# Spreading the reciprocals of an attention's denominators: through HBM and on GpSimd, or as 0/1 products on TensorE and VectorE

## The chip, the cores and the metric

One core of one Trainium2 chip runs the whole program. The metric is device time in microseconds (us), the median of several runs. Before the change it is 2108.87 us (three runs, 2107.6 to 2109.93).

## The reference

`x` has 32 batches of 512 tokens with 256 channels in float32. One pre-norm layer is computed:

```
x = x + attention(layernorm(x))          # 16 heads of 16 channels, rotary q and k, ALiBi bias
x = x + layernorm(x) @ W.T + b + (layernorm(x) @ V_r) @ C.T

attention: w = softmax(q k^T / 4 + bias);  out = (w @ v) @ proj_w.T + proj_b
```

The softmax is not normalised where the exponentials are taken. `v` has a 17th column of ones per head, so the product with the exponentials gives numerators (16 rows) and a denominator (1 row). The change is about how numerators are divided by denominators: for each batch 16 heads x 512 tokens of denominators, each valid for 16 channels.

## The kernel before

All five engines run their own hand-ordered program over the same clock of *slots*. A slot is one head: the scores of head `n` are made in slot `n`, their exponentials in slot `n+11` (`T_LAG`), the product with `v` in slot `n+12` (`PV_LAG`). A batch is 16 slots, and its other work (layer norm, projections, feed-forward) is laid into slots at fixed distances from its first head: `batch_at(slot, k)` is true in slot 16b+k. A slot has two halves; `due(half, begin, counts)` gives TensorE's pieces of such work by half. In this text halves are counted from the slot of a batch boundary: half 0 and half 1 are slot 16m, half -1 the second half of the slot before, half -4 the first half of slot 16m-2. Nothing but semaphores ties the engines together: each walks its own list in order and waits where a value is missing.

**TensorE** (`tensor_program`, L521 to L584). Every half has two `max_scores` (L436), two `exp_scores` (L446) and 32 small products with `v` (L459). Between them lies one extra piece that uses the one spare bank of PSUM, `ps_misc`: a QK chunk (L400, `QK`; 16 matmuls for a piece of 2 quarters, 8 for a piece of 1), a V, projection or feed-forward piece (L413), transposes (L387), the transposes of the row maxima (`max_rows`, L469, in half 1 of every eighth slot) or one of the two halves of `spread_denominators` (L478, 32 matmuls each, `DEN`, halves -1 and 0).

**The denominators of a batch b.** ACT copies a group's result from PSUM to `o_sb` (L902); SP moves its denominator rows to `den` and its numerators to `num` (L1106, L1108). VectorE takes reciprocals in place in two pieces, in slots 16b+29 and 16b+30 (`denominators`, L668), that is in halves -5 and -4 before boundary 16(b+2). TensorE multiplies `den` by the 0/1 matrix `spread_den`, which repeats each reciprocal over the 16 channels of its head. VectorE multiplies the result in PSUM by `num` into `attn_t` (`divide`, L676). The projection of batch b reads `attn_t` from half 2 on (`PROJ`, half 66 = slot 16b+33), and waits for `attn_done`.

**GpSimd** (L987 to L1043) in slot order: `split_max` for the row maxima first in every eighth slot (L965, L967; `max_rows` on TensorE waits for its `max_split`); layer norm 1 in slot 16m; layer norm 2; then the rotation of a QK chunk (`chunk_rotated`, L1006 and L1008, waits for ACT's copy `raw`, L820); `ROTATE` puts the rotation of the fourth chunk of a batch into slot 16m-1, the last before the boundary.

**SP** issues nearly all DMAs in the order of its own list (L1077 to L1139). In slot 16m it waits for `attn_done` of the batch before it overwrites `den` and `num`, then sends the rotated halves (`swapped`, L1118). Its wait for a semaphore stops everything behind it on SP.

**The last QK chunk** (`QK[3]`) has counts (2, 1, 1): it takes halves -4, -3 and -2, and ACT copies it to `raw` in half -2, the first half of slot 16m-1.

Around the end of the last batch TensorE has no work for a while, and dummy products (`keep_busy`, L519) are issued there.

Of the kernel before, what the change touches and what calls it, by code (L numbers as in the profile page):

```python
# [6 lines left out]
F32 = mybir.dt.float32  # L7
F32R = mybir.dt.float32r
# [33 lines left out]
T_LAG, PV_LAG = 11, 12  # L42


QK = ((-24, (2, 1, 1)), (-21, (1, 1, 1, 1)), (-10, (2, 2)), (-4, (2, 1, 1)))
V = ((-8, (2, 2)), (-6, (2, 2)))
PROJ = ((66, (2, 2)), (68, (2, 2)))
FFN = ((82, (2, 2)), (84, (2, 2)))
XT, DEN, X2T = (-26, -25), (63, 64), (79, 80)

ROTATE = (-11, -9, -4, -1)
FIRST_SLOT = -21
# [4 lines left out]
def shape_constants():  # L57

    f = np.float32
    inv_freq = (f(1.0) / np.power(f(10000.0), np.arange(0, D, 2, dtype=f) / f(D))).astype(f)  # L60
    freqs = (np.arange(N, dtype=f)[:, None] * inv_freq[None, :]).astype(f)
    sin, cos = np.sin(freqs.astype(np.float64)).astype(f), np.cos(freqs.astype(np.float64)).astype(f)


    def rows(first, second):
        a = np.stack([first.T, second.T], 0)
        return np.broadcast_to(a[None, :, :, None, :], (2, 2, D // 2, PAIRS, N)).reshape(P, N).astype(f)

    q = np.arange(P, dtype=f)[:, None]
    before = np.minimum(np.arange(P, dtype=f)[None, :] - q, 0).astype(f)  # L70
    diag = np.minimum(q - np.arange(P, dtype=f)[None, :], 0).astype(f)


    pos = np.arange(N, dtype=f)
    qpat, kpat = np.zeros((D, N), f), np.zeros((D, N), f)
    pick = np.zeros((D, 2), f)
    r = 0
    for j in range(T - 1):
        later, mine = (pos >= (j + 1) * P).astype(f), (pos // P == j).astype(f)
        for qrow, krow in ((later * (pos - j * P), -mine), (later, mine * (pos - j * P))):  # L80
            for part in range(2):
                qpat[r], kpat[r], pick[r, part] = qrow, krow, 1
                r += 1
    assert r == BIAS_ROWS

    kpat[BIAS_ROWS:], pick[BIAS_ROWS:, 0] = -1, 1

    def spread(a):  # L90
        return np.broadcast_to(a[None, :, None, :], (2, D, PAIRS, a.shape[-1])).reshape(P, -1)

    of_head = np.zeros((2, D, PAIRS, 2 * PAIRS + 1), f)
    for i in range(PAIRS):
        for r in range(2):
            of_head[r, :BIAS_ROWS, i, 2 * i + r] = 1
    of_head[:, BIAS_ROWS:, :, 2 * PAIRS] = 1
    of_head = of_head.reshape(P, -1)


    spread_den = np.zeros((G, T, HG, KC, T, 2, D, HG), f)
    for g in range(G):
        for t in range(T):
            for i in range(HG):
                spread_den[g, t, i, g // 2, t, g % 2, :, i] = 1
    spread_den = spread_den.reshape(T * H, KC * T * P)

    return {"spread_den": spread_den, "rope_cos": rows(cos, cos), "rope_sin": rows(sin, -sin), "before": before, "diag": diag,
            "qpat": np.concatenate([qpat, qpat], 0), "kpat": spread(kpat).astype(f), "pick": np.concatenate([spread(pick), of_head], 1).astype(f), "ident": np.eye(P, dtype=f)}


def layer(nc, x, qkv_w, proj_w, proj_b, slopes, w, wb, v_r, c_r, consts, out):
    ctx = ExitStack()
    with ctx:
        def sb(name, shape, dt=F32):
            return ctx.enter_context(nc.sbuf_tensor(name, shape, dt))
# [4 lines left out]
        def sem(name):  # L121
# [14 lines left out]
        minus_half = sb("minus_half", [P, T])  # L136
        eps = sb("eps", [P, T])
        ones = sb("ones", [P, 1])
        spread_den = sb("spread_den", [P, KC, T, P])
        no_max = spread_den[T * H:T * H + M_ROWS, 0, :, :].rearrange("x t p -> x (t p)")  # L140
        slope_of_row = sb("slope_of_row", [P, 2])


# [15 lines left out]
        v_one = sb("v_one", [P, 2, T, H, D + 1])  # L159
        row_max = sb("row_max", [P, 2, T, 8])  # L160
        max2 = sb("max2", [P, T, 2 * 8])
        max_t = sb("max_t", [2 * 8, N], F32R)
        junk = sb("junk", [P, 2, N], mybir.dt.bfloat16)
        pt = sb("pt", [P, 2, T, N])
        o_sb = sb("o_sb", [P, HG, P])
        den = sb("den", [P, P])
        num = sb("num", [P, KC, N])
        attn_t = sb("attn_t", [P, KC, N])
        x_res = sb("x_res", [P, T, C])
        x1 = sb("x1", [P, T, C])  # L170
        x_hat2 = x_res

        ps_s = ps("ps_s", [P, 2, N])
        ps_t = ps("ps_t", [P, T, N])
# [49 lines left out]
        num_placed = sem("num_placed")  # L224
        den_placed = sem("den_placed")
        den_done = sem("den_done")
        attn_done = sem("attn_done")
        res_loaded = sem("res_loaded")
        res_biased = sem("res_biased")
# [43 lines left out]
        tables = [  # L273
            (rope_cos[:, :], consts["rope_cos"]), (rope_sin[:, :], consts["rope_sin"]),
            (before, consts["before"]), (behind, consts["diag"]),
            (spread_den[0:T * H, :, :, :].rearrange("p a b c -> p (a b c)"), consts["spread_den"]),
            (proj_bias[:, :], proj_b.partition_broadcast(P)),
            (ffn_bias[:, :], wb.partition_broadcast(P)),
        ]
# [7 lines left out]
        def bank_of(kind, b, u):  # L287
            if b < NB - 1 or u == 0:
                return "misc"
            return {"den": "s0", "proj": "s1", "x2t": "s0", "ffn": "s1"}.get(kind, "misc")  # L290

        def bank_at(kind, b, u):
            bank = bank_of(kind, b, u)
# [70 lines left out]
        def tensor_program():  # L364
# [104 lines left out]
                    ins = pe.transpose(bank[0:2 * 8, t * P:(t + 1) * P], max2[:, t, :], ident[:, :])  # L469
                misc_filled(ins, ("max", hb), max_turned, hb + 1)  # L470

            def spread_denominators(b, kc):
                bank = misc_bank("den", b, kc)
                if kc == 0:
                    pe.wait_ge(den_done, 2 * b + 2)
                for t in range(T):
                    for q in range(QUARTERS):
                        ins = pe.matmul(bank[q * QUARTER:(q + 1) * QUARTER, t * P:(t + 1) * P],  # L478
                                        spread_den[:, kc, t, q * QUARTER:(q + 1) * QUARTER], den[:, :],
                                        start=True, stop=True, skip_group_check=True)  # L480
                misc_filled(ins, ("den", b, kc), attn_done, KC * b + kc + 1)

            def turn_weights():

                pe.wait_ge(weights_loaded, 16 * len(weights))
# [36 lines left out]
            for slot in range(FIRST_SLOT, END_SLOT):  # L522
# [15 lines left out]
                for half in range(2):  # L538
# [29 lines left out]
                    for kc in range(KC):  # L568
                        b, quarters = due(now, XT[kc])
                        if b is not None:  # L570
                            turn_tokens("xt", b, kc, x_hat, xhat_done, b + 1, xt_done)
                            if b == 0:
                                turn_factors(kc)
                        b, quarters = due(now, X2T[kc])
                        if b is not None:
                            turn_tokens("x2t", b, kc, x_hat2, xhat_done2, b + 1 + (b == NB - 1), x2t_done)
                        b, quarters = due(now, DEN[kc])
                        if b is not None:
                            spread_denominators(b, kc)
                    if hb is not None and half == 1:  # L580
                        max_rows(hb)
                    if nv is not None:
# [3 lines left out]
        def vector_program():  # L586
# [76 lines left out]
            def denominators(b, half):  # L663

                if half == 0:
                    dve.wait_ge(den_placed, 16 * G * (b + 1))
                mine = slice(half * HALF, (half + 1) * HALF)
                dve.reciprocal(den[0:T * H, mine], den[0:T * H, mine]).then_inc(den_done, 1)  # L668

            def divide(b, kc):  # L670
                dve.wait_ge(misc_full, full_at["den", b, kc])
                if kc == 0:
                    dve.wait_ge(num_placed, 16 * T * G * (b + 1))
                    if b:
                        dve.wait_ge(x1_done, 2 * b)
                dve.tensor_tensor(attn_t[:, kc, :], bank_at("den", b, kc), num[:, kc, :], ALU.mult).then_inc(attn_done, 1)  # L676

            def add_linear(kind, b, u, dst, other, other_ready, done):
                dve.wait_ge(misc_full, full_at[kind, b, u])
# [4 lines left out]
                dve.tensor_tensor(dst[:, two, :], bank.rearrange("p (t c) -> p t c", t=2),  # L684
                                  other[:, two, :], ALU.add).then_inc(done, 1)

            dve.memset(spread_den[T * H:P, :, :, :], 0.0)
            dve.memset(den[T * H:P, :], 0.0)
            dve.memset(alibi[:, 0:U_W // 2], 0.0).then_inc(cleared, 1)
            dve.wait_ge(rows_loaded, 16 * len(rows))  # L690
            slope_parts()
# [36 lines left out]
            for slot in range(FIRST_SLOT, END_SLOT):  # L728
                n, nt = head_at(slot, 0), head_at(slot, T_LAG)
                for half in range(2):  # L730
# [7 lines left out]
                        if b is not None and half == 1 - part:  # L738
                            denominators(b, part)
                    now = 2 * slot + half  # L740
                    for kc in range(KC):
                        b = complete_at(now, DEN[kc])
                        if b is not None:
                            divide(b, kc)
                    for u in range(2):
                        b = complete_at(now, *PROJ[u])
                        if b is not None:
# [161 lines left out]
        def pool_program():  # L909
# [48 lines left out]
            def split_max(hb):  # L958
# [7 lines left out]
                pool.wait_ge(max_high, hb + 1)  # L966
                pool.tensor_tensor(dst[:, :, :, 1, :], src, dst[:, :, :, 0, :], ALU.subtract).then_inc(max_split, 1)  # L967

            pool.memset(minus_half[:, :], -0.5)
            pool.memset(eps[:, :], C * EPS)  # L970
            pool.memset(ones[:, :], 1.0).then_inc(constants, 1)
# [15 lines left out]
            for slot in range(FIRST_SLOT, END_SLOT):  # L987
# [8 lines left out]
                b = batch_at(slot, 37)  # L996
                if b is not None:
                    normalise2(b)
                cc = chunk_rotated(slot)
                if cc is not None:  # L1000
                    hb, q_or_k = divmod(cc, 2)
# [43 lines left out]
        def sync_program():  # L1045
# [11 lines left out]
            def clear_max(b):  # L1057
                zeros = no_max.rearrange("x (o n) -> x o n", o=1).broadcast_to([M_ROWS, KC * PAIRS, N])
                for r in range(2):
                    row = r * HALF + M_ROW  # L1060
                    dst = at[row:(r + 1) * HALF:STEP, b % 2, :, :, 0, :].bitcast(F32)
                    sp.dma_start(dst.rearrange("x f i n -> x (f i) n"), zeros).then_inc(max_cleared, 16)

            def place_fourth_rows(f, buf, placed):
                fourth = at[BIAS_ROW::STEP, :, :, :, :, :].bitcast(F32)
                sp.wait_ge(rows_done, f + 1)
# [12 lines left out]
            for slot in range(FIRST_SLOT, END_SLOT):  # L1079
# [21 lines left out]
                if gg is not None:  # L1101
# [5 lines left out]
                    for t in range(T):  # L1107
                        sp.dma_start(num[(g % 2) * HALF:(g % 2 + 1) * HALF, g // 2, t * P:(t + 1) * P],  # L1108
                                     o_sb[32 * t:32 * t + D, :, :]).then_inc(num_placed, 16)
                hb = half_at(slot, -8)  # L1110
                if hb is not None:
                    sp.wait_ge(turned_done, 2 * hb + 2)
# [63 lines left out]
```

## Time and profile before

| what | value |
|---|---|
| median of three runs | 2108.87 us |
| span of the profiled execution | 2108.7 us |
| PE, DVE, ACT, POOL busy | 98%, 88%, 72%, 61% |
| mean granted TensorE clock | 0.989 |
| mean of the 16 DMA engines' queue 1 | 35.5% |

The page gives no other time of the profiled execution; its span is 0.2 us off the median of the runs. Names: PE is TensorE, PEld its weight loads, DVE VectorE, ACT ScalarE, POOL GpSimd, SPq the issuing of DMAs by SyncE. L436 is line 436. The busy share of PE is not its use at peak, since matmuls are pipelined.

### The profile page before, as it was taken

To read this page: it belongs to the slowest core of one execution; us is meant where nothing else is said; L and a number is where in the kernel's file an instruction comes from. 1 tells how busy PE (TensorE), PEld (TensorE's weight loads), DVE (VectorE), ACT (ScalarE), POOL (GpSimd) and SP (SyncE) were. 2 spreads that over 40 slices of the span, in tenths; PEclk is the share of its full clock that TensorE was granted. 3 is DMA by queue.
4 is the path that set the end of the run, shared out by engine and by line. 5 is a ranking of instruction groups with operands and counts; after the bars stand their busy time and mean duration, and the time that the engine had idled before them with its cause. 6 is when DMAs were issued, how large, how long until landed. Compare 5 with 4: busy or idle time off the path is not lost.

```text
span 2108.7 us, 81949 instructions
## 1 busy us (share of the span) xinstructions
PE 2074.9 (98%) x33596; PEld 1193.3 (57%) x33596; DVE 1855.8 (88%) x5459; ACT 1513.9 (72%) x2562; POOL 1296.4 (61%) x1093
## 2 busy tenths in 40 slices
PE   6999999999999999999999999999999999999998
PEld 3455555555555555555555555555555555555554
DVE  7899998988998998999898999998999999999972
ACT  2377777777777777787777777777777777777664
POOL 6357566667565667666666666666766666766512
PEclk8699999999999999999999999999999999999999
DMA  5343333433333433334333334334333334333311
GB/s 156 92 115 102 87 112 105 112 116 104 94 103 107 114 113 105 96 101 124 94 113 109 100 97 121 104 105 123 101 86 115 104 109 121 102 95 104 97 51 39
DMA packets 158935, 218.78 MB, mean 104 GB/s; under 512 B 19072, under 2 KB 104960, under 8 KB 158560
## 3 DMA queue, kind: packets, MB, share of 16 engines
q1 hardware_dynamic: 157280, 211.44, 35.5%
q8 instruction: 265, 4.34, 0.9%
q10 hardware_dynamic: 1280, 2.10, 0.3%
q14 instruction: 110, 0.90, 0.1%
HBM read 36.52 MB, written 16.78 MB: 25 GB/s over the span
## 4 chain that ended last, share of the span: by engine, by line
PE 91%; DVE 1%; ACT 1%; issue 1%; POOL 0%; DVEq 0%
PE ps_s L436 30%; PE ps_o L459 21%; PE ps_misc L413 18%; PE ps_misc L400 12%; PE ps_misc L387 3%; PE ps_misc L478 3%; PE ps_t L446 2%; PE ps_misc L469 2%; DVE junk L648 1%; ACT pt L840 0%; PE ps_t L519 0%; ACT x_res L788 0%; ACT x_res L783 0%; DVE x_hat L684 0%; DVE x_res L633 0%
## 5 line engine op out<-in xcount | busy, mean ns | idle before, releaser
L648 DVE CUSTOM_DVE_ANT_0 junk<-ps_s,alibi 128x512 bf16<-128x512 f32 x2004 | 1302.7, 687 | 185.7 <-PE ps_s L436 153.6
L840 ACT ACTIVATE pt<-ps_t 128x1024 f32<-128x1024 f32 x1024 | 1049.6, 1025 | 450.5 <-DVE ps_t L661 441.4
L446 PE MATMUL ps_t<-at 64*128 64x512 f32 x2048 | 762.2, 451 | 2.3 <-ACT pt L840 2.0
L436 PE MATMUL ps_s<-at 64*128 64x512 f32 x2004 | 757.7, 454 | 3.6 <-DVE row_max L648 2.8
L459 PE MATMUL ps_o<-pt,v_one 128*17 128x128 f32 x16384 | 637.4, 273 | 1.4 <-ACT pt L840 1.3
L459 PEld LDWEIGHTS ps_o<-pt,v_one 128*17 128x17 f32 x16384 | 441.1, 98 | 184.2 <-issue 46.0
L436 PEld LDWEIGHTS ps_s<-at 64*128 64x128 f32 x2004 | 325.6, 184 | 240.9 <-DVE row_max L648 133.4
L661 DVE TENSOR_TENSOR ps_t<-ps_t,diag 128x256 f32<-128x256 f32 x1024 | 435.5, 425 | 14.5 <-PE ps_t L446 14.4
L1006 POOL TENSOR_TENSOR rope_b<-raw,rope_sin 128x512 f32<-128x512 f32 x128 | 164.5, 1285 | 327.3 <-ACT raw L820 323.6
L1022 POOL TENSOR_TENSOR halves<-rope_a,swapped 128x512 fp32r<-128x512 f32 x126 | 159.3, 1287 | 322.8 <-DMA swapped<-rope_b 322.8
L446 PEld LDWEIGHTS ps_t<-at 64*128 64x128 f32 x2048 | 328.1, 184 | 13.9 <-ACT pt L840 8.7
L400 PE MATMUL ps_misc<-xt,wqkv_t 128*32 128x256 f32 x4096 | 304.2, 394 | 2.0 <-ACT v_one L796 0.7
L400 PEld LDWEIGHTS ps_misc<-xt,wqkv_t 128*32 128x32 f32 x4096 | 95.5, 109 | 144.0 <-issue 88.3
L648 DVE DVE_READ_ACCUMULATOR2_ANT row_max<- 128x1 f32 x2048 | 169.8, 83 | 0.0
L1008 POOL TENSOR_TENSOR rope_a<-raw,rope_cos 128x512 f32<-128x512 f32 x128 | 165.0, 1289 | 0.0
L1029 POOL TENSOR_TENSOR halves<-rope_a,halves 128x512 fp32r<-128x512 f32 x126 | 159.8, 1293 | 0.0
L1025 POOL TENSOR_TENSOR rope_a<-rope_a,swapped 128x512 f32<-128x512 f32 x126 | 159.3, 1289 | 0.0
L413 PE MATMUL ps_misc<-wqkv_t,xt 128*32 128x256 f32 x2048 | 137.2, 386 | 2.2 <-DVE ps_o L714 1.5
L413 PE MATMUL ps_misc<-proj_t,attn_t 128*32 128x256 f32 x2016 | 134.7, 385 | 1.2 <-DVE attn_t L676 1.2
L413 PE MATMUL ps_misc<-ffn_t,x_in 128*32 128x256 f32 x2016 | 134.7, 385 | 0.1
L820 ACT COPY raw<-ps_misc 128x512 f32<-128x512 f32 x128 | 74.5, 582 | 39.4 <-PE ps_misc L400 34.2
L413 PEld LDWEIGHTS ps_misc<-wqkv_t,xt 128*32 128x32 f32 x2048 | 53.8, 109 | 71.5 <-issue 23.2
(105 smaller groups left out, 1801.0 us busy)
## 6 DMA issues: line engine op xcount, KB each, us to landing
at<-halves SPq DMA_DIRECT2D x192, 512.0 KB, 4.0
swapped<-rope_b SPq DMA_DIRECT2D x256, 128.0 KB, 2.6
x_in<-in_L_attn_x_dram SPq DMA_DIRECT2D x32, 512.0 KB, 5.2
num<-o_sb SPq DMA_DIRECT2D x512, 32.0 KB
x_res<-in_L_attn_x_dram SPq DMA_DIRECT2D x32, 512.0 KB, 4.3
out_dram<-x_hat SPq DMA_DIRECT2D x32, 512.0 KB, 5.8
at<-spread_den SPq DMA_DIRECT2D x60, 64.0 KB
at<-max_t ACTq DMA_DIRECT2D x128, 16.0 KB
```

The costliest lines, as they stand in the source:

```text
L400: ins = pe.matmul(bank[q * QUARTER:(q + 1) * QUARTER, columns], wqkv_t[:, kc, col:col + QUARTER], xt[:, kc, columns], start=(kc == 0), sto ...
L413: ins = pe.matmul(bank[q * QUARTER:(q + 1) * QUARTER, part * C:(part + 1) * C], src[:, kc, tok:tok + QUARTER], weight[:, kc, :], start=(kc ...
L436: pe.matmul(scores_bank(n, t), operand(n, 0)[:, t * P:(t + 1) * P], operand(n, 1), start=True, stop=True).then_inc(s_done, 1)
L446: pe.matmul(ps_t[:, j, :], operand(n, 1)[:, j * P:(j + 1) * P], operand(n, 0), start=True, stop=True).then_inc(t_done, 1)
L459: ins = pe.matmul(ps_o[32 * t:32 * t + D + 1, hh, :], v_one[:, b % 2, j, h, :], pt[:, h % 2, j, t * P:(t + 1) * P], start=(j == 0), stop=( ...
L648: dve.tensor_tensor_reduce(unused, scores_bank(n, t), alibi[:, off:off + N], 1.0, LOWEST, ALU.add, ALU.max, row_max[:, hb % 2, t, hh:hh + ...
L661: dve.tensor_tensor(blocks, blocks, table, ALU.add).then_inc(diag_done, 1)
L840: act.activation(pt[:, h % 2, 2 * pair:2 * pair + 2, :], ps_t[:, 2 * pair:2 * pair + 2, :], ACT.Exp).then_inc(exp_done, 1)
L1006: pool.tensor_tensor(rope_b[:, q_or_k, :], raw[:, :], rope_sin[:, :], ALU.mult) \
L1008: pool.tensor_tensor(rope_a[:, q_or_k, :], raw[:, :], rope_cos[:, :], ALU.mult) \
L1022: pool.tensor_tensor(halves[:, s, 0, :], rope_a[:, s, :], swapped[:, s, :], ALU.add) \
L1029: pool.tensor_tensor(halves[:, s, 1, :], rope_a[:, s, :], halves[:, s, 0, :].bitcast(F32), ALU.subtract).then_inc(low_done, 1)
```

## The change

- `spread_den`, its 0/1 table and the 64 matmuls per batch (`DEN`) are gone from TensorE, and VectorE's `divide` with them.
- In slot 16b+30, behind everything else of that slot but the moving of `swapped` and `at`, SP waits for both reciprocals, writes them with four DMAs to a tensor in HBM, waits until all four have landed, and reads them back with four DMAs, each row repeated over 16 partitions, into a new tile `spread`.
- In slot 16b+31 GpSimd waits for all four and multiplies `spread` by `num` in two instructions. They stand ahead of the rotation of the fourth QK chunk in the same slot.
- The last QK chunk is cut (1, 1, 1, 1): halves -4 to -1, and ACT's copy of it moves to half -1, the second half of slot 16m-1.
- `no_max` and `max_t` share a new tile `turned`; at the end of the last batch the denominators no longer use the bank `s0`.

```diff
-QK = ((-24, (2, 1, 1)), (-21, (1, 1, 1, 1)), (-10, (2, 2)), (-4, (2, 1, 1)))
+QK = ((-24, (2, 1, 1)), (-21, (1, 1, 1, 1)), (-10, (2, 2)), (-4, (1, 1, 1, 1)))
-XT, DEN, X2T = (-26, -25), (63, 64), (79, 80)
+XT, X2T = (-26, -25), (79, 80)
+SPREAD_SLOT, DIVIDE_SLOT = 30, 31
...
+        recip_dram = nc.dram_tensor("recip_dram", (NB, H, N), F32).ap()
...
-                        b, quarters = due(now, DEN[kc])
-                        if b is not None:
-                            spread_denominators(b, kc)
...
-                    for kc in range(KC):
-                        b = complete_at(now, DEN[kc])
-                        if b is not None:
-                            divide(b, kc)
...
+            def divide(b, kc):
+                if kc == 0:
+                    pool.wait_ge(num_placed, 16 * T * G * (b + 1))
+                    pool.wait_ge(spread_placed, 16 * G * (b + 1))
+                    if b:
+                        pool.wait_ge(x1_done, 2 * b)
+                pool.tensor_tensor(attn_t[:, kc, :], spread[:, kc, :], num[:, kc, :], ALU.mult).then_inc(attn_done, 1)
...
                     normalise2(b)
+                b = batch_at(slot, DIVIDE_SLOT)
+                if b is not None:
+                    for kc in range(KC):
+                        divide(b, kc)
                 cc = chunk_rotated(slot)
...
+            def park_denominators(b):
+
+                sp.wait_ge(den_done, 2 * b + 2)
+                for g in range(G):
+                    dst = recip_dram[b, HG * g:HG * (g + 1), :].rearrange("i (t q) -> t i q", t=T)
+                    sp.dma_start(dst, den[g * T * HG:(g + 1) * T * HG, :]).then_inc(den_parked, 16)
+
+            def spread_denominators(b):
+
+                sp.wait_ge(den_parked, 16 * G * (b + 1))
+                if b:
+                    sp.wait_ge(attn_done, KC * b)
+                for g in range(G):
+                    src = recip_dram[b, HG * g:HG * (g + 1), :].rearrange("(o i) q -> o i q", o=1).broadcast_to([D, HG, N])
+                    sp.dma_start(spread[(g % 2) * HALF:(g % 2 + 1) * HALF, g // 2, :], src).then_inc(spread_placed, 16)
...
+                b = batch_at(slot, SPREAD_SLOT)
+                if b is not None:
+                    park_denominators(b)
+                    spread_denominators(b)
```

## Rows read from the trace of the kernel before

**Rows 1.** Busy time by stretch: stretch, its length, then PE, PEld, DVE, ACT, POOL, PEclk, DMA.

```profile
150.00:2000.00 1850.00, 1849.51 (x30881) 1072.93 (x30869) 1673.89 (x4951) 1387.33 (x2348) 1187.53 (x997) 1.00 0.38 106
```

**Rows 2.** The view of line 1042, which runs once per batch: duration, first and last start.

```profile
L1042 POOL TENSOR_TENSOR x_res<-x_res,proj_bias x32: 2373/2394/2431, 146.9 to 2076.5; 128x1024 f32<-128x1024 f32 x32
```

**Rows 3.** Timeline of PE around one batch boundary: start, duration, line, tiles.

```profile
1031.92 0.50 PE L436 MATMUL ps_s<-at 64*128 64x512 f32 x1
...
1034.02 0.50 PE L436 MATMUL ps_s<-at 64*128 64x512 f32 x1
...
1035.73 0.50 PE L436 MATMUL ps_s<-at 64*128 64x512 f32 x1
...
1037.80 0.49 PE L436 MATMUL ps_s<-at 64*128 64x512 f32 x1
...
1040.04 0.50 PE L436 MATMUL ps_s<-at 64*128 64x512 f32 x1
...
1042.15 0.50 PE L436 MATMUL ps_s<-at 64*128 64x512 f32 x1
...
1042.82 0.60 PE L469 MATMUL ps_misc<-ident,max 128*16 128x128 f32 x4
```

**Rows 4.** Timeline of DVE, same stretch.

```profile
1034.16 0.54 DVE L668 RECIPROCAL den<-den 64x64 f32<-64x64 f32 x1
...
1039.74 0.69 DVE L676 TENSOR_TENSOR attn_t<-ps_misc,num 128x512 f32<-128x512 f32 x1
```

**Rows 5.** Timeline of POOL, same stretch; in brackets idle time and what ended it.

```profile
1038.44 1.28 POOL L1006 TENSOR_TENSOR rope_b<-raw,rope_sin 128x512 f32<-128x512 f32 x1 [8.87 <-ACT raw L820]
...
1040.92 0.25 POOL L965 TENSOR_TENSOR max<-row_max,ones 128x32 fp32r<-128x32 f32 x1
1041.24 0.25 POOL L967 TENSOR_TENSOR max<-row_max,max 128x32 f32<-128x32 f32 x1
```

**Rows 6.** Timeline of SP: four DMAs issued in a row, twice.

```profile
1043.24 2.51 SPq L1108 DMA_DIRECT2D num<-o_sb  x4
1045.85 3.44 SPq L1118 DMA_DIRECT2D swapped<-rope_b  x4
```

**Rows 7.** Timeline of the end of the program, SP, DVE and PEld.

```profile
2083.03 0.59 SPq L1106 DMA_DIRECT2D den<-o_sb  x1
...
2084.81 0.96 DVE L668 RECIPROCAL den<-den 64x64 f32<-64x64 f32 x2 [4.25 <-DMA den<-o_sb]
...
2089.01 1.48 PEld L413 LDWEIGHTS ps_misc<-proj_t,attn_t 128*32 128x32 f32 x32 [1.41 <-DVE attn_t L676]
```

**Rows 8.** SP's waits: the last store, from issue's end to landing, total, times, longest.

```profile
SPq L1140 <- DMA out_dram<-x_hat: 2.6, 1, 2.6
```

**Rows 9.** DMA to landing: line 1118 (`swapped`, 128 KB each), and the page's issues.

```profile
DMA to landing us min/median/max: 2.3/2.6/4.7
...
x_res<-in_L_attn_x_dram SPq DMA_DIRECT2D x32, 512.0 KB, 4.3
```

**Rows 10.** Timeline of ACT, the copy of the fourth QK chunk and the exponentials around it.

```profile
1037.78 0.58 ACT L820 COPY raw<-ps_misc 128x512 f32<-128x512 f32 x1
...
1038.75 1.02 ACT L840 ACTIVATE pt<-ps_t 128x1024 f32<-128x1024 f32 x1
```

**Rows 11.** Timeline of PE early in the program.

```profile
40.62 4.89 PE L436 MATMUL ps_t<-at 64*128 64x512 f32 x9 [4.46 <-DMA at<-halves]
...
82.41 0.79 PE L436 MATMUL ps_s<-at 64*128 64x512 f32 x1 [1.63 <-DVE row_max L648]
...
85.61 0.79 PE L436 MATMUL ps_s<-at 64*128 64x512 f32 x1
```

**Rows 12.** Busy time by stretch early in the program, columns as in rows 1.

```profile
39.00:40.00 1.00, 0.00 (x0) 0.00 (x0) 0.00 (x0) 0.00 (x0) 1.00 (x2) 1.00 0.91 170
...
41.00:42.00 1.00, 1.00 (x3) 0.73 (x3) 0.49 (x1) 0.00 (x0) 0.00 (x0) 0.50 0.95 256
...
87.00:88.00 1.00, 1.00 (x16) 0.42 (x12) 1.00 (x5) 0.26 (x1) 1.00 (x2) 0.56 0.21 72
```

More of the change, by code:

```diff
@@ L98, in shape_constants @@
     of_head = of_head.reshape(P, -1)
[L101 to L108, printed above, removed]
+    return {"rope_cos": rows(cos, cos), "rope_sin": rows(sin, -sin), "before": before, "diag": diag,
             "qpat": np.concatenate([qpat, qpat], 0), "kpat": spread(kpat).astype(f), "pick": np.concatenate([spread(pick), of_head], 1).astype(f), "ident": np.eye(P, dtype=f)}
@@ L138, in layer @@
         ones = sb("ones", [P, 1])
-        spread_den = sb("spread_den", [P, KC, T, P])
-        no_max = spread_den[T * H:T * H + M_ROWS, 0, :, :].rearrange("x t p -> x (t p)")
         slope_of_row = sb("slope_of_row", [P, 2])
@@ L161, in layer @@
         max2 = sb("max2", [P, T, 2 * 8])
-        max_t = sb("max_t", [2 * 8, N], F32R)
+        turned = sb("turned", [P, N], F32R)
+        max_t = turned[0:2 * 8, :]
+        no_max = turned[HALF:HALF + M_ROWS, :].bitcast(F32)
         junk = sb("junk", [P, 2, N], mybir.dt.bfloat16)
@@ L165, in layer @@
         o_sb = sb("o_sb", [P, HG, P])
-        den = sb("den", [P, P])
+        den = sb("den", [T * H, P])
+        spread = sb("spread", [P, KC, N])
         num = sb("num", [P, KC, N])
@@ L226, in layer @@
         den_done = sem("den_done")
+        den_parked, spread_placed = sem("den_parked"), sem("spread_placed")
         attn_done = sem("attn_done")
@@ L275, in layer @@
             (before, consts["before"]), (behind, consts["diag"]),
-            (spread_den[0:T * H, :, :, :].rearrange("p a b c -> p (a b c)"), consts["spread_den"]),
             (proj_bias[:, :], proj_b.partition_broadcast(P)),
@@ L289, in bank_of @@
                 return "misc"
-            return {"den": "s0", "proj": "s1", "x2t": "s0", "ffn": "s1"}.get(kind, "misc")
+            return {"proj": "s1", "x2t": "s0", "ffn": "s1"}.get(kind, "misc")
         def bank_at(kind, b, u):
@@ L470, in max_rows @@
                 misc_filled(ins, ("max", hb), max_turned, hb + 1)
[L472 to L481, printed above, removed]
             def turn_weights():
@@ L667, in denominators @@
                 mine = slice(half * HALF, (half + 1) * HALF)
[L668 to L676, printed above, removed]
+                dve.reciprocal(den[:, mine], den[:, mine]).then_inc(den_done, 1)
             def add_linear(kind, b, u, dst, other, other_ready, done):
@@ L685, in add_linear @@
                                   other[:, two, :], ALU.add).then_inc(done, 1)
-            dve.memset(spread_den[T * H:P, :, :, :], 0.0)
-            dve.memset(den[T * H:P, :], 0.0)
+            dve.memset(no_max, 0.0)
             dve.memset(alibi[:, 0:U_W // 2], 0.0).then_inc(cleared, 1)
```

## The prediction

> **What bounds the kernel now.** I read the busy time by stretch first. Between 150 and 2000 us PE is busy 1849.5 of 1850 us at clock 1.00, DVE 1673.9 [rows 1]: PE's order of work sets the pace and DVE is close behind. Then the period: line 1042 runs once a batch, 31 periods lie between 146.9 and 2076.5, so one is 62.25 us [rows 2]. Then PE's timeline around one boundary [rows 3], where L436 opens each half. Half -4 (1031.92) lasts 2.10, half -3 1.71, half -2 2.07, half -1 (with L478) 2.24, half 0 (with L478) 2.11; `max_rows` (L469) starts at 1042.82, which is 10.90 us after half -4 began. I use that clock: t = 0 at 1031.92.
>
> **What is removed.** Of the 64 small matmuls per batch one half goes from half -1 and one from half 0. Half -1 then holds 8 QK matmuls and half 0 nothing. A half with 8 lasts 1.71 [rows 3]. One with nothing is no longer PE's: DVE is next, and I put it at 1.65, DVE's 2.11 in half 0 less most of one divide (0.69, stepped at about 0.6) [rows 3, 4]. Half -4 goes from 16 matmuls to 8: at best 2.10 to 1.71. Best sum: 0.39 + 0.53 + 0.46 = 1.38 us per batch, 31 times about 43 us. DVE loses its two divides; with PE and DVE equally late there, both removals are needed for this sum. That would be 2066 us, and would be the whole story if nothing were late.
>
> **What is added, step by step.** The two reciprocals stay where they are. The second starts at 1034.16 and takes 0.54, so it ends at t = 2.78 [rows 4]; shortening half -4 cannot make it earlier, since it lies in that half. From here one chain runs:
>
> 1. Park: four issues on SP. Four in a row took 2.51, so 0.63 each [rows 6]. The last begins 1.9 after the first. From its issue to its landing: a small one in SBUF took from 2083.03 to the reciprocal at 2084.81, 1.78 [rows 7]. A write to HBM is only shown for 512 KB, 2.6 after the issue ended, some 3.0 in all [rows 8]. These rows lie between 3.7 and 4.9; I take 4.3, the middle, since 8 KB is small but goes to HBM.
> 2. Spread: SP waits for all four, then issues four more, with 128 KB landing each. Three steps of 0.6 (four for `num`) to 0.86 (four for `swapped`, 3.44), then 2.3 (least for 128 KB in SBUF) to 4.3 (512 KB from HBM) [rows 6, 9]: 4.1 to 6.9. I take 5.1, nearest to the median 2.6 of `swapped`, which is 128 KB.
> 3. Both: 9.4 (7.8 to 11.7). The data are in `spread` at t = 2.8 + 9.4 = 12.2, where the kernel before has already passed `max_rows` at 10.90.
> 4. POOL's two multiplies: same shape as the rotation, two of which take 2.48 from 1038.44 to 1040.92 [rows 5]. Done at t = 14.7; `attn_done` is given here.
> 5. Behind them in the same slot stands the rotation of the fourth chunk, 2.5: t = 17.2. Behind that, first in slot 16m, `split_max`: 1040.92 to 1041.49, 0.6: t = 17.8 [rows 5].
> 6. `max_rows` on PE waits for that `max_split`, and PE executes in order: everything behind it, the products with `v` of half 1, the projection and all scores, stands still. With the wake of an engine it starts at t = 18.0, against 10.90 before.
>
> The Trainium skill (DMA: Bandwidth & Descriptors, Anatomy of one DMA) puts a DMA's fixed cost at about 2.0 us, mostly the confirmation of the write, and calls HBM the heaviest target. The 1.78 in SBUF agrees; no row shows a small write to HBM. With 2.0 for each landing, the chain would be 1.9 + 2.0 + 1.9 + 2.0 = 7.8, an estimate from that page, and the stall 1.6 us shorter.
>
> The cover in step 4 looks ample in the profile: POOL was idle for 8.87 us before the rotation [rows 5], and a multiply placed there costs nothing. But it can't run there: POOL's idle time ends at t = 6.5 and the data come at 12.2. So the wait is the cost, not the 2.5 us.
>
> Without the stall PE would have reached `max_rows` at about t = 9.5 (10.90 less 1.38), so it stands idle for some 8.5 us, and the period grows by 18.0 - 10.9 = 7.1 us. The 1.38 saved are inside the stall and worth nothing. What lies behind resumes in its old distances: POOL's layer norm, the `swapped` DMAs (SP gets `attn_done` at 14.7, issues 2.5 + 0.6 for `num` and `den`, before the stall is over) come no later relative to PE than now, and the projection in half 2 finds `attn_done` long given. DVE and ACT run dry in the same gap.
>
> **The clock.** Early in the program PE stood still for 4.46 us before 40.62; the granted clock was 1.00 (2.4 GHz) at 39 to 40 us and 0.50 (1.2 GHz) at 41 to 42 [rows 11, 12]. It came back between 87 and 88, some 5.4 us after PE's work had become dense at 82.41. At the low level a half took 3.20 (82.41 to 85.61), though without the products with `v`, against 2.10. A gap of 8.5 us every batch will do the same. If PE is slow for 4 to 5 us behind each gap and half of that is lost, it is 2.0 us per batch; bounds 0 (it doesn't fall, or falls and DVE hides it) and 2.6. The Trainium skill (TensorE: Matmul & The Clock Gate, HAM oscillation) warns of just this, a gap repeated in each tile of a loop, after which the engine starts slow each time; the trace's one gap agrees.
>
> **Sum.** Per boundary 7.1 + 2.0 = 9.1, for b = 0 to 29: 273 us. For b = 30 there is no rotation behind the multiplies, 2.5 less: 6.5. The last batch has no cover: now its reciprocals end at 2085.77 and the projection starts at 2089.01, 3.2 later [rows 7]; after, 9.4 + 2.5 + 0.1 = 12.0, so 8.8 more, and the clock falls there too, since the dummy products are issued before: 2. Sum 10.8. Total 2108.7 + 273 + 6.5 + 10.8 = 2399; the span is 0.2 off the median of the runs, so I say 2400.
>
> **Rivals.**
> - *The gap is there, the clock costs nothing.* Against it the 4.46 us gap. For it: DVE is nearly as slow as PE and could hide part of a short slow stretch. 2108.7 + 30 x 7.1 + 4.5 + 8.8 = 2335. Chance 0.13.
> - *The clock stays low long behind each gap.* For it: early on it stayed at 0.50 for 46 us. Against: the load then was thin, and it rose soon after it became dense. At 3.2 against 2.1 a half for a third of the 32 halves, about 12 us more per batch: 2335 + 31 x 12, near 2700. Chance 0.07.
> - *The copy of the chunk, not the transfers, is what is late.* Should the data land by t = 5 (a chain of 2.2), POOL multiplies in its idle time. Then the rotation waits for ACT's copy, which now stands behind the exponentials of half -2. They started at 1038.75 (t = 6.8), 1.02 long, and the copy takes 0.58; with half -4 shorter by 0.4 it ends near t = 8.0 [rows 10]; with 2.5 and 0.6 `max_rows` starts at 11.2, against 10.90 now. All that was saved is given back: 2109 to 2118. Chance 0.04, half of it within the uncertainty.
> - *The other side: faster.* Both the transfers and the copy are in time, PE and DVE shed 1.38 us in each batch: 2066, plus 8.8 at the end, 2075. It decides at the point where the data land before t = 5 and the copy before t = 6.5. For it speaks that POOL is idle just there [rows 5]. Against it every row on landing: two round trips cannot fit into 2.2 us, when one alone takes 1.78. Also in this case goes that semaphores or landings are far quicker than the rows, or that I misplace who waits. Chance 0.06, of which I give half to faster, the rest to same and slower.
>
> **How the numbers follow.** The forecast has 0.70. Its own range is by the chain's ends: 7.8 gives 5.5 per batch and with 1 us for the clock 2108.7 + 31 x 6.5 + 9 = 2319; 11.7 with 2.6 gives 12.0 and 2495. To hold 8 in 10 I reach down to the case without a cost of the clock at a short chain, 2290, and end at 2485, which leaves out the long slow clock. Two per mille, 4 us, is what a measurement of this kernel can tell from no change. Faster 0.03, within 0.03, slower 0.94.
>
> **What would show it.** At every boundary PE idle for 7 to 10 us in half 1 ahead of L469, ended by POOL's `split_max`; POOL idle ahead of the first multiply, ended by a DMA on `spread`; SP waiting some 4 us between the four parking and the four spreading issues; the granted clock below 1 behind the gap, its mean near 0.96; DVE's busy time less by 64 x 0.69 = 44 us [rows 4] and POOL's more by 64 x 1.28 = 82 [rows 5]. It is wrong if PE's longest wait is elsewhere (the projection on `attn_done`, the scores on `stacked`), if the chain from the second reciprocal to the first multiply is not within 7.8 to 11.7, or if the period is not within 67 to 75 us.

## The result, and the profile after

The changed kernel takes 2375.10 us (median of 4 runs, 2372.05 to 2381.50) against 2108.23 (2104.95 to 2109.93): ratio 1.127, 95% interval 1.1249 to 1.1291. It is slower by 267 us. The forecast was 2400 with a range of 2290 to 2485. The profiled execution spans 2370.4 us at a mean clock of 0.929, against 2108.7 at 0.989.

First, from the page of the changed kernel, the busy times, the shares of the chain of waits, the group of `max_rows` (L465 now), and the issue of `spread`:

```profile
PE 2109.2 (89%) x31548; PEld 1172.4 (49%) x31548; DVE 1813.8 (77%) x5394; ACT 1509.8 (64%) x2562; POOL 1371.9 (58%) x1157
...
PE 58%; issue 17%; SPq 9%; POOL 6%; DMA 3%; ACT 1%; DVE 1%; POOLq 0%; DVEq 0%; ACTq 0%
...
L465 PE MATMUL ps_misc<-ident,max 128*16 128x128 f32 x256 | 51.7, 341 | 217.2 <-POOL max L936 217.2
...
spread<-recip_dram SPq DMA_DIRECT2D x128, 128.0 KB, 2.6
```

No engine became the bound: DVE and POOL are at 77 and 58%. What is new is the idle time in front of one group, 217.2 us, all of it ended by POOL's `split_max`. The stretch that [rows 1] show for before, and line 1023, which answers to 1042 in [rows 2]:

```profile
150.00:2260.00 2110.00, 1895.07 (x29015) 1059.77 (x29016) 1642.55 (x4915) 1389.38 (x2354) 1265.44 (x1063) 0.93 0.35 101
```

```profile
L1023 POOL TENSOR_TENSOR x_res<-x_res,proj_bias x32: 2373/2388/2413, 140.2 to 2328.3; 128x1024 f32<-128x1024 f32 x32
```

PE was busy without a break before; now it is idle for a tenth of the stretch, at clock 0.93. The period is (2328.3 - 140.2) / 31 = 70.58 us, 8.33 more than before. Who waits for whom, as total, times and longest:

```profile
POOL attn_t L944 <- issue: 442.1, 31, 21.9
...
PE ps_misc L465 <- POOL max L936: 217.2, 32, 8.4
...
PE ps_misc L409 <- POOL attn_t L944: 11.0, 1, 11.0
```

The projection (L409) waited for `attn_done` once only, in the last batch. So the rival wait named in the prediction is not there in the other 31.

Now one boundary, to be laid beside [rows 3] to [rows 6]. Half -4 starts at 1215.44, which is t = 0. PE:

```profile
1215.44 0.50 PE L432 MATMUL ps_s<-at 64*128 64x512 f32 x1
...
1222.75 0.49 PE L432 MATMUL ps_s<-at 64*128 64x512 f32 x1
...
1224.14 0.50 PE L432 MATMUL ps_s<-at 64*128 64x512 f32 x1
...
1231.80 1.01 PE L465 MATMUL ps_misc<-ident,max 128*16 128x128 f32 x4 [6.57 <-POOL max L936]
```

DVE, SP and POOL of the same stretch, one fence each:

```profile
1217.31 0.54 DVE L650 RECIPROCAL den<-den 64x64 f32<-64x64 f32 x1
```

```profile
1217.88 2.66 SPq L1050 DMA_DIRECT2D recip_dram<-den  x4
1221.69 2.48 SPq L1059 DMA_DIRECT2D spread<-recip_dram  x4
```

```profile
1226.21 2.48 POOL L944 TENSOR_TENSOR attn_t<-spread,num 128x512 f32<-128x512 f32 x2 [13.29 <-issue]
1228.65 1.26 POOL L987 TENSOR_TENSOR rope_b<-raw,rope_sin 128x512 f32<-128x512 f32 x1
1229.87 1.26 POOL L989 TENSOR_TENSOR rope_a<-raw,rope_cos 128x512 f32<-128x512 f32 x1
1231.09 0.24 POOL L934 TENSOR_TENSOR max<-row_max,ones 128x32 fp32r<-128x32 f32 x1
1231.40 0.25 POOL L936 TENSOR_TENSOR max<-row_max,max 128x32 f32<-128x32 f32 x1
```

Read down, this is the whole chain: reciprocal done at t = 2.41, parking issued at 2.44, spreading issued at 6.25, multiplies from 10.77, rotation from 13.21, split from 15.65, `max_rows` at 16.36 against 10.90 before. POOL stood idle for 13.29 us and then had everything to do at once. The view puts that idle time down to "issue", not to a DMA; that the transfers end it is shown by the run without them, below.

One boundary is a sample, and neither of these two is typical. In [rows 3] and [rows 4] the second reciprocal starts at t = 2.24 and `max_rows` at 10.90. In 22 of the 30 boundaries of batches 0 to 29 before, the reciprocal starts at about 1.87, as in the very next one, which has `max_rows` at t = 10.53:

```profile
1095.00 0.50 PE L436 MATMUL ps_s<-at 64*128 64x512 f32 x1
...
1096.87 0.54 DVE L668 RECIPROCAL den<-den 64x64 f32<-64x64 f32 x1
...
1105.53 0.60 PE L469 MATMUL ps_misc<-ident,max 128*16 128x128 f32 x4
```

After, the boundary shown has a short chain, 8.4 us from the end of the second reciprocal to the multiplies; over the 30 boundaries it is 8.3 to 10.2, mean 8.84. So sizes are taken below from means over these boundaries, read in the same way: `max_rows` at t = 10.57 before (10.43 to 11.05) and at 16.85 after (16.30 to 18.21), 6.28 later.

The clock behind the gap, by stretches of 2 us (columns as in [rows 1]):

```profile
1224.00:1226.00 2.00, 1.24 (x12) 0.55 (x4) 2.00 (x8) 1.39 (x2) 0.00 (x0) 1.00 0.70 194
1226.00:1228.00 2.00, 0.00 (x0) 0.00 (x0) 0.58 (x3) 0.08 (x1) 1.79 (x2) 0.68 0.00 0
1228.00:1230.00 2.00, 0.00 (x0) 0.00 (x0) 0.00 (x0) 0.00 (x0) 2.00 (x3) 0.50 0.00 1
...
1234.00:1236.00 2.00, 2.00 (x16) 0.82 (x20) 1.33 (x5) 0.34 (x1) 1.92 (x2) 0.50 0.76 174
1236.00:1238.00 2.00, 2.00 (x32) 0.96 (x25) 0.38 (x2) 1.02 (x1) 1.50 (x2) 0.76 0.04 12
1238.00:1240.00 2.00, 2.00 (x38) 1.14 (x36) 2.00 (x6) 0.00 (x0) 2.00 (x3) 1.00 0.00 0
```

It falls from 1.00 (2.4 GHz) to 0.50 (1.2 GHz) in the gap and is back some 5 us after PE resumed at 1231.80. Two pieces of the projection, equal in shape, show the price, the first at 0.50, the second at 1.00:

```profile
1234.88 1.93 PE L409 MATMUL ps_misc<-proj_t,attn_t 128*32 128x256 f32 x16
...
1237.97 1.07 PE L409 MATMUL ps_misc<-proj_t,attn_t 128*32 128x256 f32 x16
```

The end of the program, where [rows 7] stand for before:

```profile
2336.47 0.96 DVE L650 RECIPROCAL den<-den 64x64 f32<-64x64 f32 x2 [4.25 <-DMA den<-o_sb]
...
2346.01 2.48 POOL L944 TENSOR_TENSOR attn_t<-spread,num 128x512 f32<-128x512 f32 x2 [15.34 <-issue]
...
2348.64 3.64 PE L409 MATMUL ps_misc<-proj_t,attn_t 128*32 128x256 f32 x32 [11.04 <-POOL attn_t L944]
```

From the end of the reciprocals (2337.43) to the projection it is 11.2 us, 3.2 before. From the last run of line 1023 to the end of the span it is 42.1 us, 32.2 before.

### The profile page after: what moved, and what is told of

Same layout as the page of the kernel before. It is cut to its first block, busy times and chain, and to the rows that moved or that the text cites. A ratio compares the mean times of both kernels' runs of the same rounds, so it can differ in the third digit from the quotient of the medians.

```text
span 2370.4 us, 78106 instructions
## 1 busy us (share of the span) xinstructions
PE 2109.2 (89%) x31548; PEld 1172.4 (49%) x31548; DVE 1813.8 (77%) x5394; ACT 1509.8 (64%) x2562; POOL 1371.9 (58%) x1157
## 4 chain that ended last, share of the span: by engine, by line
PE 58%; issue 17%; SPq 9%; POOL 6%; DMA 3%; ACT 1%; DVE 1%; POOLq 0%; DVEq 0%; ACTq 0%
PE ps_s L432 18%; PE ps_o L455 14%; PE ps_misc L409 11%; PE ps_misc L396 7%; SPq L1105 6%; DMA num<-o_sb 3%; PE ps_misc L383 3%; PE ps_misc L465 2%; POOL attn_t L944 2%; SPq L1103 2%; PE ps_t L442 2%; POOL rope_b L987 2%; POOL rope_a L989 2%; SPq L1043 1%; ACT o_sb L871 1%
## 5 line engine op out<-in xcount | busy, mean ns | idle before, releaser
L432 PE MATMUL ps_s<-at 64*128 64x512 f32 x2004 | 786.7, 465 | 2.4 <-DVE row_max L630 1.6
L442 PE MATMUL ps_t<-at 64*128 64x512 f32 x2048 | 778.3, 460 | 3.7 <-ACT pt L809 2.5
L455 PE MATMUL ps_o<-pt,v_one 128*17 128x128 f32 x16384 | 659.2, 280 | 4.3 <-ACT pt L809 1.3
L432 PEld LDWEIGHTS ps_s<-at 64*128 64x128 f32 x2004 | 336.4, 189 | 250.9 <-DVE row_max L630 131.2
L442 PEld LDWEIGHTS ps_t<-at 64*128 64x128 f32 x2048 | 339.8, 189 | 26.6 <-ACT pt L809 20.5
L944 POOL TENSOR_TENSOR attn_t<-spread,num 128x512 f32<-128x512 f32 x64 | 79.4, 1261 | 455.3 <-issue 442.1
L465 PE MATMUL ps_misc<-ident,max 128*16 128x128 f32 x256 | 51.7, 341 | 217.2 <-POOL max L936 217.2
L783 ACT CAST turned<-ps_misc 16x512 fp32r<-16x512 f32 x64 | 36.2, 566 | 228.6 <-PE ps_misc L465 228.6
L409 PE MATMUL ps_misc<-proj_t,attn_t 128*32 128x256 f32 x2016 | 157.5, 437 | 11.0 <-POOL attn_t L944 11.0
L887 POOL TENSOR_TENSOR var_eps<-squares,eps 128x4 f32<-128x4 f32 x64 | 12.9, 202 | 246.3 <-ACT x_res L757 242.5
```

Source lines behind the costliest of these rows:

```text
L409: ins = pe.matmul(bank[q * QUARTER:(q + 1) * QUARTER, part * C:(part + 1) * C], src[:, kc, tok:tok + QUARTER], weight[:, kc, :], start=(kc ...
L432: pe.matmul(scores_bank(n, t), operand(n, 0)[:, t * P:(t + 1) * P], operand(n, 1), start=True, stop=True).then_inc(s_done, 1)
L442: pe.matmul(ps_t[:, j, :], operand(n, 1)[:, j * P:(j + 1) * P], operand(n, 0), start=True, stop=True).then_inc(t_done, 1)
L455: ins = pe.matmul(ps_o[32 * t:32 * t + D + 1, hh, :], v_one[:, b % 2, j, h, :], pt[:, h % 2, j, t * P:(t + 1) * P], start=(j == 0), stop=( ...
```

## Experiments

Medians; ratios are to the kernel before, with a 95% interval; the period is worked out as above.

| kernel | us | ratio | period, us | clock |
|---|---|---|---|---|
| before | 2108.23 | 1 | 62.25 | 0.989 |
| after | 2375.10 | 1.127 (1.1249 to 1.1291) | 70.58 | 0.929 |
| no_transfers | 2115.41 | 1.0043 (1.0026 to 1.0061) | 62.35 | 0.991 |
| no_transfers_qk211 | 2075.43 | 0.9859 (0.9828 to 0.9891) | 61.14 | 0.992 |
| rotate_first | 2178.76 | 1.0337 (1.0312 to 1.0362) | 64.06 | 0.980 |
| warm_gap | 2464.78 | 1.1711 (1.1677 to 1.1745) | 73.38 | 0.991 |
| warm_gap7 | 2312.80 | 1.0955 (1.0904 to 1.1005) | 68.42 | 0.990 |
| early_reciprocals | 2346.39 | 1.1110 (1.1081 to 1.1139) | 69.61 | 0.938 |
| qk211 | 2371.87 | 1.1242 (1.1210 to 1.1273) | 70.50 | 0.929 |
| combined | 2142.71 | 1.0152 (1.0124 to 1.0180) | 63.15 | 0.986 |

And the boundaries, as means over those of batches 0 to 29: end of the second reciprocal, start of the first multiply by `spread` and start of `max_rows`, all counted from the start of half -4, and the distance from one half -4 to the next. That distance leaves out the shorter last periods, which the period above has in it.

| kernel | reciprocal | multiply | `max_rows` | half -4 to half -4 |
|---|---|---|---|---|
| before | 2.47 | | 10.57 | 62.83 |
| after | 2.41 | 11.25 | 16.85 | 71.22 |
| no_transfers | 2.44 | | 10.87 | 62.98 |
| no_transfers_qk211 | 2.41 | | 9.62 | 61.73 |
| rotate_first | 2.44 | 11.21 | 10.88 | 64.45 |
| warm_gap | 2.41 | 11.39 | 21.85 | 73.95 |
| warm_gap7 | 2.43 | 11.38 | 16.90 | 68.99 |
| early_reciprocals | 0.89 | 10.00 | 15.61 | 70.28 |
| combined | 0.92 | 9.97 | 10.43 | 63.62 |

**no_transfers.** Is it the two round trips, or POOL's multiplies? Parking and spreading are left out, so the output is not divided by the real denominators.

```diff
 (SP)   -  four sp.dma_start(recip_dram...) and the call of spread_denominators(b)
 (POOL) -  pool.wait_ge(spread_placed, 16 * G * (b + 1))
        +  pool.memset(spread[:, :, :], 0.01)     # once, at the start
```

> The changed kernel without its eight transfers per batch: the reciprocals go nowhere, the tile that GpSimd multiplies by holds one constant (so the attention is not divided by its denominators); GpSimd's two multiplies stay in their place ahead of the rotation. My theory (the wait for the transfers, ahead of the rotation and of the split of the row maxima, is the loss): the gap ahead of the transposes of the row maxima goes, the granted clock is back at 0.99, and GpSimd multiplies in idle time. What is left is that the fourth QK chunk is copied a half later: its copy ended 7.6 us after half -4 began, so the transposes can start at 7.6 + 2.5 + 0.6 + 0.15 = 10.85, against 10.90 before: 2100 to 2115 us. Rival (the loss is GpSimd's 82 us more of work, or the smaller QK pieces): it stays above 2150. Rival (all that was removed is gained): 2066.

Measured 2115.41, at the upper edge. All 64 multiplies on POOL are still in it, so 260 of the 267 us go with the transfers and the waits for them. But nothing is gained either, and its PE shows why:

```profile
1105.14 0.60 PE L465 MATMUL ps_misc<-ident,max 128*16 128x128 f32 x4 [1.05 <-POOL max L936]
```

`max_rows` still waits 1.05 us for the split, 32.6 us in all in 31 waits. That is the rival of the late copy: chunk four, now finished a half later, has its copy behind the exponentials, and the rotation and the split follow the copy.

**no_transfers_qk211.** The same, with the chunk as early as before; the same part is left out.

```diff
-QK = (..., (-4, (1, 1, 1, 1)))
+QK = (..., (-4, (2, 1, 1)))
```

> As no_transfers (again the attention is not divided by its denominators), with the last QK chunk cut (2, 1, 1) as before the change. If the late copy of the chunk is what eats the gain there, it now comes a half earlier and the saving of halves -1 and 0 comes through: half -4 is back at 2.1 us, so about 1.0 us per batch or 30 us below before: 2075 to 2085 us. If the copy is not what is late, it is slower than no_transfers by half -4's 0.4 us, 12 us in all.

Measured 2075.43, and the wait is gone:

```profile
1083.47 0.60 PE L465 MATMUL ps_misc<-ident,max 128*16 128x128 f32 x4
```

So the removed products and divides are worth 33 us against before once nothing is late, and cutting the chunk over four halves costs 40 us (2075.43 to 2115.41), which is more than that gain.

**rotate_first.** Only the order on POOL: split and rotation ahead of the multiplies, transfers kept. Nothing that `max_rows` needs then waits for a DMA.

```diff
-SPREAD_SLOT, DIVIDE_SLOT = 30, 31
+SPREAD_SLOT, DIVIDE_SLOT = 30, 32
         split_max(hb)
+        b = batch_at(slot, DIVIDE_SLOT)   # this block stood
+        ...                               # ahead of the rotation
```

> The changed kernel with GpSimd's two multiplies moved behind the rotation and the split of the row maxima (slot 16b+32). Transfers as they are. My theory: nothing that the transposes of the row maxima need stands behind the wait now; they start near 10.85 us after half -4. The data land at 10.8, the multiplies end at 13.3, and the projection, wanted near 11.5 to 12.5, waits for 1 to 2 us: a period longer than before by 0.5 to 1.5, no fall of the clock in the middle of the program, 8 us more at the end: 2130 to 2165 us. Rival (the transfers themselves are the loss wherever the wait stands, by contention or because another engine waits): above 2250.

Measured 2178.76, 14 us above the range. It gives back 196 of the 267 us. PE and POOL at one boundary, where half -4 starts at 1121.29:

```profile
1132.14 0.60 PE L465 MATMUL ps_misc<-ident,max 128*16 128x128 f32 x4 [1.06 <-POOL max L936]
...
1134.84 1.07 PE L409 MATMUL ps_misc<-proj_t,attn_t 128*32 128x256 f32 x16 [0.87 <-POOL attn_t L944]
```

```profile
1132.19 2.51 POOL L944 TENSOR_TENSOR attn_t<-spread,num 128x512 f32<-128x512 f32 x2 [0.19 <-issue]
```

`max_rows` is at t = 10.85, within 0.3 of the mean before; the 1.06 us that it waits are those of the late copy, as in no_transfers. The projection waits 0.87 us here and starts at t = 13.55. Over the 30 boundaries it starts at 13.86 on the mean, where it was 12.46 before: 1.40 of the 1.62 us by which the distance from boundary to boundary has grown. The distances from boundary to boundary scatter between 63.8 and 66.6. The rest of the miss is at the end: behind the last run of line 1023 lie 46.0 us for 32.2, 13.8 more, where the expectation had 8. Why the end costs more than in the changed kernel (42.1) was not tried.

**warm_gap.** What does the clock alone cost? Dummy products keep PE busy while it waits for the split.

```diff
 def max_rows(hb):
     bank = misc_bank("max")
+    if hb % 2 == 1 and hb >= 3:
+        for _ in range(14):
+            pe.matmul(bank, ident[:, :], wqkv_t[:, 0, 0:N], start=True, stop=True)
```

> The changed kernel with 14 dummy products of 0.43 us on TensorE in each gap (31 times, ahead of the wait for the split row maxima, into the bank that the transposes overwrite). The wait stays as it is; only the clock is kept up. If the clock costs what the period says (8.33 us longer, of which 5.46 is the later start of the transposes, so 2.9 behind it): the granted clock is near 0.99 and the time falls by 31 x 2.6 to 2.9: 2285 to 2300 us. If the clock is harmless because VectorE would be the bound behind the gap: within 15 us of 2375.

Measured 2464.78, far off: the dummies are too long.

```profile
1265.20 12.28 PE L465 MATMUL ps_misc<-wqkv_t,ident 128*128 128x512 f32 x28
...
1277.32 0.60 PE L468 MATMUL ps_misc<-ident,max 128*16 128x128 f32 x4
```

Each product ran as two instructions of 0.43 us: 12.28 us instead of the 6 of the gap, and the split had long been done (1271.55). As a probe of the clock it still serves. `max_rows` comes at t = 21.85 on the mean, 11.28 later than before, and the boundaries lie 11.12 further apart: at a clock of 0.991 a delay costs no more than itself, 0.16 less. In the changed kernel a delay of 6.28 costs 8.39, that is itself and 2.11. The difference, 2.3 us per batch, is the clock. (The expectations of warm_gap and warm_gap7 have 2.9 and 2.7: they set one boundary of each kernel, with `max_rows` at 10.90 and at 16.36, against mean periods.)

**warm_gap7.** The same with `range(7)`, which fits into the gap.

> As warm_gap, with 7 dummy products instead of 14. In warm_gap each product was two instructions of 0.43 us, so 14 took 12.3 us and ran 5.4 us past the point where the row maxima were ready; its period still shows the price of the clock: the transposes came 10.96 us later than before and the period was 11.13 longer, while in the changed kernel they came 5.46 later and the period was 8.33 longer, so 2.7 us of it is the clock. With 7 products (6.1 us) the gap is filled and not overrun. If that reading holds: granted clock near 0.99, period 62.25 + 5.5 to 5.9, time 2375 - 31 x 2.6 = 2295 (2280 to 2310). If the clock is harmless: within 15 us of 2375.

Measured 2312.80, 3 us above the range.

```profile
1261.65 6.28 PE L465 MATMUL ps_misc<-wqkv_t,ident 128*128 128x512 f32 x14
...
1269.42 0.60 PE L468 MATMUL ps_misc<-ident,max 128*16 128x128 f32 x4 [1.49 <-POOL max L939]
```

62 us less than the changed kernel at an unchanged order and with more work on PE. This is the cleanest price of the clock: on the mean `max_rows` starts at 16.90, as late as in the changed kernel (16.85), and the boundaries lie 71.22 - 68.99 = 2.2 us closer together.

**early_reciprocals.** The chain starts a half earlier.

```diff
-b = batch_at(slot, (29, 30)[part])
-if b is not None and half == 1 - part:
+b = batch_at(slot, 29)
+if b is not None and half == part:
```

> The changed kernel with both reciprocals one half earlier (VectorE, slot 16b+29, halves 0 and 1), nothing else. My theory: the chain begins 1.8 us earlier (SP is busy until 0.6 us after half -4 began, the reciprocal ends at 0.3 instead of 2.4), so the data land and the row maxima are turned 1.8 us earlier, and each period is shorter by just that: 31 x 1.8 = 55 us: 2320 us, with the gap at 4.8 us and the clock still falling, since 4.46 us were enough early in the program. If the clock no longer falls: another 84 us less, 2236. If VectorE now waits for the denominators' DMA, the gain is smaller by that wait. Rival (the start of the chain doesn't decide, but POOL's or PE's own work): no change within 10 us.

Measured 2346.39, 29 us less than the changed kernel, about half of what was hoped for. DVE, and its wait in the view of waits:

```profile
1203.36 0.55 DVE L650 RECIPROCAL den<-den 64x64 f32<-64x64 f32 x1 [1.74 <-DMA den<-o_sb]
...
1205.36 0.54 DVE L650 RECIPROCAL den<-den 64x64 f32<-64x64 f32 x1
```

```profile
DVE den L650 <- DMA den<-o_sb: 34.4, 28, 4.3
```

The first reciprocal now comes before its input; DVE waited 34.4 us in 28 waits. So the second one ends 1.5 us earlier on the mean and not the 2.1 expected, the chain is 0.3 longer (9.11), and `max_rows` comes 1.2 earlier. The gap ahead of L465 was still 5.08 us in the boundary that I read, and the mean clock only 0.938.

**qk211.** The transfers kept, only the chunk as early as before.

```diff
-QK = (..., (-4, (1, 1, 1, 1)))
+QK = (..., (-4, (2, 1, 1)))
```

> The changed kernel with the last QK chunk cut (2, 1, 1) as before, nothing else. In the changed kernel the copy of the chunk (7.6 us after half -4 began) is ready well before the multiplies end (13.25), so an earlier copy is worth nothing, and half -4 is longer again, which ends the second reciprocal 0.37 us later: 31 x 0.37 = 11 us slower, 2386 (2375 to 2392). If the late copy is part of the loss here as it was without transfers (40 us there): 2335 to 2350.

Measured 2371.87, below the range and the same as the changed kernel (2375.10). The 40 us that this edit is worth without the transfers are worth nothing behind them. The expectation also let the second reciprocal come 0.37 later; it doesn't: half -4 starts at 1214.68 there, and

```profile
1216.55 0.54 DVE L650 RECIPROCAL den<-den 64x64 f32<-64x64 f32 x1
```

is at t = 1.87, as in the changed kernel (1217.31 - 1215.44) and as in most boundaries before. The 0.37 was the difference of the one boundary in [rows 4] from its neighbours.

**combined.** All that helped: rotate_first, early_reciprocals, the chunk in two halves (`(-4, (2, 2))`), and `keep_busy(14)` for `keep_busy(4)` ahead of the last projection.

> A version that keeps TensorE free of the 0/1 products and tries to hide the rest: multiplies behind the rotation and the split (slot 16b+32), last QK chunk cut (2, 2) so that it is copied in half -3, reciprocals one half earlier, 14 dummy products instead of 4 where the last batch waits. Copy at 5 us after half -4 began, rotation until 7.5 to 8, split until 8.5, data in SBUF at 9.0, multiplies until 11.5; the projection is wanted near 11.9, against 12.77 before. Nothing waits, 0.9 us per batch or 27 us are gained and 8 are lost at the end: 2090 us (2080 to 2110). If the denominators' DMA lands too late for the earlier reciprocals, VectorE waits 1 to 3 us per batch and it ends at 2130 to 2180.

Measured 2142.71, the second of the two cases. Its waits:

```profile
DVE den L650 <- DMA den<-o_sb: 36.3, 28, 4.3
...
PE ps_misc L409 <- POOL attn_t L944: 16.7, 17, 2.5
```

It is 232 us faster than the changed kernel and still 1.5% slower than before. Of the 37 us between the two spans some 24 are the boundaries (0.79 each) and 13 the end, where 45.6 us lie behind the last run of line 1023 for 32.2. DVE waits for `den` as in early_reciprocals, and the projection waited in 17 batches. How much each of the two holds it back was not tried apart.

## Why the prediction was right, and where its sizes were off

The mechanism held step by step: two round trips behind the second reciprocal, POOL's multiplies behind them, rotation and split behind the multiplies, PE in order behind the split, then the low clock. no_transfers shows the first link, rotate_first the order on POOL, warm_gap and warm_gap7 the last.

- *Start of the chain.* Forecast t = 2.78, measured 2.41. Nothing became earlier: 2.41 is also what most boundaries before have (mean 2.47). The boundary that the prediction read was one of the 8 late ones of 30.
- *Park.* Forecast 4.3 (3.7 to 4.9), mean 3.9. In the boundary shown four issues took 2.66, the last began 2.0 after the first, and SP went on 1.8 later, of which it waited 1.15; the sign on record, a wait of some 4 us, mistook the whole park for the wait. The middle between SBUF and a 512 KB store was too careful: a small write to HBM was about as quick as one into SBUF (1.78, [rows 7]).
- *Spread.* Forecast 5.1 (4.1 to 6.9), mean 4.9, 4.5 in the boundary shown. The landing was the 2.6 of `swapped` [rows 9] at the median, as taken; the issues were shorter, 2.48 for four instead of 3.44.
- *Chain.* So 8.84 for 9.4, within 7.8 to 11.7. The Trainium skill (DMA: Bandwidth & Descriptors, Anatomy of one DMA) with its 2.0 per landing gave 7.8. That section is on DMAs that GpSimd issues, these are SP's. It is 1.0 short on the mean, nearly all in the 128 KB landings, and its HBM as heaviest target doesn't show at these sizes.
- *Multiplies, rotation, split, wake.* Forecast 5.8 behind the data, measured 5.6.
- *Stall.* The shift of `max_rows` is 6.28 on the mean for 7.1. It comes to t = 16.85 for 18.0: 0.95 because the data come at 11.25 for 12.2, 0.2 from the work behind them. Against that, before had it at 10.57 and not at 10.90. PE's gap was 217.2 us in 32 waits, 6.8 each, for 8.5. The 1.38 us of removed work were 1.2 (half 1 starts at t = 8.69 on the mean, 9.91 before) and vanish in the stall, as forecast.
- *Clock.* Forecast 2.0 with bounds 0 and 2.6, measured 2.2 to 2.3 (warm_gap7 and warm_gap). The forecast took half of a slow stretch of 4 to 5 us; it was just over 5, and a little less than half of it is lost. That rules out the rival in which the clock costs nothing, and the one of a clock that stays low: it was back at 1.00 by 1238.
- *Sum.* Per boundary 6.3 + 2.1 = 8.4 for 9.1 (the 2.1 are the clock's 2.3 less the 0.2 that the boundaries are shorter behind `max_rows` in the runs without a slow stretch too), so the error is the stall's, 0.8, and the clock's 0.1 goes the other way. Over the whole program: the 31 periods of line 1023 are 258.5 us longer, the end 9.9 (forecast 10.8; the projection 8.0 later for 8.8), and the first run of that line comes 6.7 us earlier (140.2 for 146.9), which was not forecast. 258.5 + 9.9 - 6.7 = 261.7, the whole between the two spans. The forecast span was 2399: of the 28.6 us below it some 21 are the boundaries and 6.7 that first run.
- *Counts.* DVE's busy time fell by 42 us (forecast 44), POOL's rose by 75.5 (82). The mean clock is 0.929, where 0.96 was forecast. The low stretch there was counted only behind the gap, yet the second half of the gap is at 0.50 as well.
- *The late copy*, priced at 2109 to 2118 if the data were early, measured 2115. *Both in time*, priced at 2075, measured 2075, but by luck: the price had 1.38 us saved per batch and 8.8 lost at the end; the run saved 1.11 per period, with half -4 as long as before, and lost 2.8 at the end (35.0 for 32.2), since it has no transfers there either. The condition of both, data by t = 5, did not hold.

## What to carry to other kernels

Before work is moved from products to transfers, count the round trips behind the last input and look at what stands in order behind the consumer: here 8.8 us of transfers became a stall of PE because one engine's queue put a needed rotation and split behind the multiply. Reordering that queue gave back 196 us of 267, far more than starting the chain earlier (29). Price a gap on TensorE in a loop at more than its length: here 6.8 us idle per batch cost another 2.2 us or so at half clock. And don't set one boundary against a mean period: one boundary before and one after, each off by some 0.4 us, made the clock look like 2.7 to 2.9.

## What the hardware did that I had not expected

- An 8 KB write to HBM was confirmed about 1.8 us after its issue began, as one within SBUF (1.78), and 128 KB read from HBM landed in 2.6 us at the median, as from SBUF to SBUF.
- An f32 product of 128x512 with a 128x128 weight ran as two instructions of 0.43 us, 0.86 together, so 14 of them took 12.28 us.
- The transfers did not get slower with PE kept busy: from the second reciprocal to the multiplies it is 8.84 us on the mean in the changed kernel and 8.95 with 7 dummies, within a scatter of 8.3 to 10.2.
